# Preparing the expert stage inside the last attention group, and running the first expert's gate right behind the last values product

## The chip, the cores and the metric

One NeuronCore of a Trainium2 chip runs the whole program in one launch. The metric is the device time of that launch in microseconds (us). The engines are TensorE (PE, with its weight loads as PEld), VectorE (DVE), ScalarE (ACT), GpSimd (POOL) and the DMA issue queue of SyncE (SP). They run their own instruction lists and meet only at semaphores. TensorE has a granted clock, which the rows give as a share of full speed: 1.00 is 2.4 GHz and 0.50 is 1.2 GHz.

## The reference

Four transformer layers over 1024 tokens of width 256 in float32. Each layer takes the layer norm of x and adds an attention and a feed-forward branch of the same normed rows. The change lies in layer 2, between its attention and its mixture of experts:

```python
xn = _layernorm(x, axis=-1)
x = x + _L2_attn_ref(xn, w_qkv, w_out) + _L2_ffn_ref(xn, gate_w, w_gate, ...)

# attention: 16 heads of width 16, causal over 1024 tokens
attn = softmax(q @ k.T * scale, causal);  out = (attn @ v) @ w_out.T
# experts: 8 routed, 2 chosen per token, plus one shared expert of width 256
x1 = silu(xf @ w_gate[e].T);  x3 = xf @ w_up[e].T
routed = sum_e comb[:, e] * ((x1 * x3) @ w_down[e].T)
out = routed + sigmoid(xf @ se_gate_w.T) * shared

# layer 3 rounds its weights to -1, 0, 1 by their mean magnitude
gamma = mean(abs(w));  q = clip(round(w / (gamma + 1e-8)), -1, 1)
```

## The kernel before

All of x stays in SBUF, as do the weights of the layer at hand. Layer 2's attention handles the 16 heads in four groups of four (`GROUPS[2]`, the last is `LAST`). A group walks over eight key tiles `kt` of 128. For each tile PE makes the scores of the group's heads into the two banks of psA (one head per bank while kt is under 4, two heads of half width from then on), ACT takes their exponentials into Pr, POOL sets the part above the diagonal to zero, and PE multiplies the values with them into psO, one tile behind the scores. In every group but the last, PE also makes score products into psD for the row maxima of a later group, and DVE reduces them. At a group's end ACT copies psO to OT (`output`), PE transposes OT back to token rows (`output_transposes`), and DVE divides by the softmax sums into xn (`outputs`).

The expert stage needs float32 precision out of single-pass products, so each operand is cut into a high part and a low rest, and each product is made of three: high by high, high by low, low by high. The normed rows xnT (feature-major, two chunks) are cut by ACT into `x2_high` and by DVE into `x2_low`. The weights of one expert's gate and up side are one "piece" (m = 0 to 9: eight experts and two halves of the shared one). ACT cuts a piece's high part (`cut_piece`), POOL its low rest (`piece_low`), three pieces ahead on ACT. The trace shows `x2_high` as x_high and `x2_low` as x_low.

For each m PE then makes 12 products of 512 columns into psA (the gate, `features`) and 12 into two banks of psD and psO (the up side, `features_half`), ACT takes silu of the gate, POOL multiplies it with the routing weights (which SP broadcast from `d_cb` over Pr), and DVE multiplies with the up side into Qs, cuts the low rest of an earlier expert's hidden values, and rounds one piece of layer 3's weights (`quantise`). The rounding needs the sums of magnitudes (`magnitudes`, on DVE), which one small product with ones (`gsum`) adds up over the partitions.

No planner sets the order. Each engine's list is written out in its own function, and an engine that waits holds up all that stands behind it in its list. Units of psA and of the psD/psO banks are numbered (`A`, `DU`), and the semaphores a_filled, a_drained, d_filled and d_drained count through them.

Of the kernel before, what the change touches and what calls it, by code (L numbers as in the profile page):

```python
# [11 lines left out]
P = 128  # L12
# [122 lines left out]
def build(nc, ins, out):  # L135
    with ExitStack() as ctx:
# [82 lines left out]
        x2_high, x2_low = over("Ks", "x2_high", [P, DC, T], 5 * T), over("xnT", "x2_low", [P, DC, T])  # L219
# [8 lines left out]
        w3m_high, w3m_low = over("Ks", "w3m_high", [P, 4 * DC, D], 5 * T), over("Vh", "w3m_low", [P, 4 * DC, D])  # L228
# [86 lines left out]

        def piece(m):
            return pieces_k[:, m] if m < 6 else pieces_x[:, m - 6]
# [63 lines left out]
        def maxima_of(i):  # L381
# [11 lines left out]
            + [(f"att{i}", A_GROUP) for i in GROUPS[2]] + [("oT2", DC), ("gate2", E + DC)]  # L393
# [332 lines left out]
        def _(pool):  # L726
# [148 lines left out]
            for i in GROUPS[2]:  # L875
                for kt in range(NT):
                    mask_exponentials(i, kt)

# [7 lines left out]
            piece_low(0)  # L886
            piece_low(1)
            for e in range(E):
                if e > 0:
                    piece_low(e + 1)  # L890
                pool.wait_ge(comb_in[e], 16)
                pool.wait_ge(a_drained, A["oT2"] + e + 1)
                pool.tensor_tensor(gate[:, e % 2, :], gate[:, e % 2, :], slot(Pr, e), ALU.mult).then_inc(gated, 1)
# [15 lines left out]
        def _(act):  # L909
# [35 lines left out]

            def attention(groups):
                for i in groups:
                    for kt in range(NT):
# [190 lines left out]
            def cut_piece(m):  # L1139

                if m == E:
                    act.wait_ge(wsu_in, 16)
                for w, _, high_part in piece_sources(m):
                    op = act.activation(high_part, w, ACT.Copy)
                op.then_inc(piece_cut, 1)
# [59 lines left out]
        def _(dve):  # L1205
# [146 lines left out]
            def attention(groups):  # L1352
# [10 lines left out]
                for i in groups:  # L1363
                    nxt = i + 1 if i + 1 in groups else None
                    for kt in range(NT):
# [18 lines left out]
                if groups[0] > 0:  # L1384
                    magnitudes()
# [197 lines left out]
            for c in range(DC):  # L1583
                dve.wait_ge(x2_cut, c + 1)
                dve.tensor_tensor(x2_low[:, c, :], xnT[:, c, :], x2_high[:, c, :], ALU.subtract).then_inc(x2_split, 1)
# [17 lines left out]
            for m in range(E + DC):  # L1603
                if m < E:
                    dve.wait_ge(gated, m + 1)
                else:
                    dve.wait_ge(a_drained, A["oT2"] + m + 1)
# [8 lines left out]
                for half in range(2):  # L1616
                    gated_up(slot(Qs, m) if m < E else slot(Ks, m - E), gate[:, m % 2, :], half)
# [73 lines left out]
        def _(pe):  # L1691
# [193 lines left out]
            def attention(groups):  # L1885
# [287 lines left out]
            shared = lambda t: [(slot(Ks, m)[:, t], w_sd[:, m, :]) for m in range(DC)]  # L2173
# [131 lines left out]
```

## Time and profile before

| | us |
|---|---|
| median of 3 runs | 937.09 |
| lowest, highest | 931.89, 938.28 |
| the profiled execution's own time | 939.37 |
| its span | 937.7 |
| PE busy, share of the span | 848.1, 90% |
| DVE busy | 563.3, 60% |
| ACT busy | 387.6, 41% |
| POOL busy | 235.9, 25% |

The 1.67 us between the profiled execution's time and its span lie around the program. Busy shares are means over stages with different limits, and a stage has to be read from its own rows. A row of the timeline gives start, duration, engine, line, operation, output and inputs, the count of like instructions merged into it, and in square brackets how long the engine was idle before it and what ended that. A row of the chain of waits gives start, duration, engine, output, line and count.

### The profile page before, as it was taken

The page shows a single profiled execution, that of the slowest core. Times are in us where ns is not written, and L with a number is a line of the kernel's source. Part 1 is how long each engine was busy: PE and PEld are TensorE (multiplying, and loading weights), DVE is VectorE, ACT ScalarE, POOL GpSimd, SP SyncE. Part 2 cuts the span into 40 slices and gives each one's busy share as a digit, 9 for nine tenths or more (in the row PEclk, how much of TensorE's full clock was granted, in tenths as well). Part 3 has the DMA queues.
Part 4 walks back from the last instruction along what each step waited for, and adds up shares of the span by engine and source line. Part 5 has one row for each costly group of instructions (what it writes and reads, how often), then busy time and mean ns, then how long its engine had stood idle before and what let it go on. Part 6 is the DMA issues. An engine that isn't in the chain of part 4 may idle for free.

```text
span 937.7 us, 12052 instructions
## 1 busy us (share of the span) xinstructions
PE 848.1 (90%) x4835; PEld 500.3 (53%) x4835; DVE 563.3 (60%) x999; ACT 387.6 (41%) x477; POOL 235.9 (25%) x211
## 2 busy tenths in 40 slices
PE   8999989989998998997899998779999889989997
PEld 3555443444344434444478794523333248889776
DVE  4976747775777577226543544577777325974552
ACT  3732434445544554653433402215556763510240
POOL 4641312421141113613221101400111137810110
PEclk9889987999999999997989998868999989999999
DMA  6472186414631850203100003949000052000001
GB/s 185 90 248 56 68 145 116 104 55 84 119 80 53 143 151 1 74 4 117 41 1 1 1 1 138 141 103 119 2 1 1 1 201 80 0 1 1 0 1 45
DMA packets 35584, 64.99 MB, mean 69 GB/s; under 512 B 6164, under 2 KB 14908, under 8 KB 35460
## 3 DMA queue, kind: packets, MB, share of 16 engines
q1 hardware_dynamic: 34952, 64.08, 29.2%
q8 instruction: 38, 0.62, 0.3%
q10 hardware_dynamic: 576, 0.13, 0.1%
q14 instruction: 18, 0.15, 0.1%
HBM read 44.35 MB, written 16.29 MB: 65 GB/s over the span
## 4 chain that ended last, share of the span: by engine, by line
PE 66%; DVE 21%; ACT 5%; DMA 4%; issue 2%; POOL 2%; SPq 1%; DVEq 0%; ACTq 0%; POOLq 0%
PE psD L1715 11%; PE psA L1715 11%; PE psO L1853 10%; DVE mx L1291 10%; PE psD L1798 9%; PE psA L1816 8%; PE psO L1715 7%; PE psA L1815 3%; PE psD L1800 2%; ACT Pr L961 1%; DVE hid_low L1611 1%; PE psD L1867 1%; DMA Ks<-in_c_ones4b 1%; DVE x L1326 1%; POOL Pr L812 1%
## 5 line engine op out<-in xcount | busy, mean ns | idle before, releaser
L1291 DVE TENSOR_REDUCE mx<-psD 128x1 f32<-128x512 f32 (+3 forms) x418 | 259.7, 658 | 109.0 <-PE psD L1800 76.1
L961 ACT ACTIVATE Pr<-psA 128x1024 f32<-128x1024 f32 (+3 forms) x192 | 162.2, 865 | 177.2 <-PE psA L1816 176.6
L812 POOL TENSOR_SCALAR_AFFINE_SELECT Pr<-Pr 128x512 f32<-128x512 f32 x96 | 60.9, 635 | 401.1 <-ACT Pr L961 325.3
L966 ACT ACTIVATE Pr<-psA 128x1024 f32<-128x1024 f32 (+3 forms) x96 | 63.3, 702 | 59.5 <-PE psA L1816 59.2
L1853 PE MATMUL psO<-Pr,Vh 128*32 128x512 f32 (+3 forms) x768 | 80.8, 500 | 3.2 <-POOL Pr L812 2.6
L1815 PE MATMUL psA<-Qr,Kr 128*128 128x512 f32 (+3 forms) x192 | 74.7, 402 | 0.7 <-ACT xnT L921 0.7
L1800 PE MATMUL psD<-maskq,identb 128*128 128x128 bf16 x350 | 72.8, 232 | 0.0
L1798 PE MATMUL psD<-Kg,Qs 96*128 96x512 bf16 (+3 forms) x192 | 56.0, 334 | 11.5 <-DVE mx L1291 6.5
L1816 PE MATMUL psA<-Qr,Kr 113*128 113x512 f32 (+3 forms) x192 | 65.8, 349 | 0.0
L1798 PE MATMUL psD<-Kr,Qr 80*128 80x512 bf16 (+3 forms) x166 | 56.6, 370 | 4.7 <-DVE mx L1291 3.3
L1798 PE MATMUL psD<-Ks,Qs 96*128 96x512 bf16 (+3 forms) x166 | 54.7, 359 | 4.5 <-DVE mx L1291 3.7
L1816 PE MATMUL psA<-Qs,Ks 97*128 97x512 bf16 (+3 forms) x192 | 46.7, 337 | 5.3 <-ACT Pr L961 3.3
L1816 PE MATMUL psA<-Qs,Kg 97*128 97x512 bf16 (+3 forms) x192 | 47.7, 343 | 4.2 <-ACT Pr L961 1.8
L1798 PEld LDWEIGHTS psD<-Kg,Qs 96*128 96x128 bf16 x192 | 17.7, 97 | 61.7 <-DVE mx L1291 40.3
L1815 PEld LDWEIGHTS psA<-Qr,Kr 128*128 128x128 f32 x192 | 37.0, 193 | 14.7 <-ACT Pr L966 8.4
L1798 PEld LDWEIGHTS psD<-Kr,Qr 80*128 80x128 bf16 x166 | 17.5, 106 | 47.1 <-DVE mx L1291 36.3
L1798 PEld LDWEIGHTS psD<-Ks,Qs 96*128 96x128 bf16 x166 | 16.8, 103 | 47.2 <-DVE mx L1291 41.4
L1853 PE MATMUL psO<-Pr,Vg 128*32 128x512 f32 (+3 forms) x384 | 41.0, 506 | 0.1
L1800 PEld LDWEIGHTS psD<-maskq,identb 128*128 128x128 bf16 x350 | 36.5, 104 | 5.9 <-issue 3.0
L1816 PEld LDWEIGHTS psA<-Qr,Kr 113*128 113x128 f32 x192 | 36.9, 192 | 2.7 <-issue 0.7
L1396 DVE TENSOR_TENSOR x<-x,psD 128x512 f32<-128x512 f32 x11 | 7.6, 687 | 44.8 <-PE psD L1715 37.3
L934 ACT ACTIVATE ln<-ln 128x2 f32<-128x2 f32 (+1 forms) x11 | 2.2, 204 | 73.6 <-DVE ln L1240 73.6
(420 smaller groups left out, 1714.6 us busy)
## 6 DMA issues: line engine op xcount, KB each, us to landing
Qr<-d_qr SPq DMA_DIRECT2D x18, 512.0 KB, 11.2
d_qr<-WB SPq DMA_DIRECT2D x9, 512.0 KB, 4.1
Pr<-d_cb SPq DMA_DIRECT2D x8, 512.0 KB, 7.6
Qs<-d_gq SPq DMA_DIRECT2D x24, 128.0 KB, 4.1
Qs<-d_q SPq DMA_DIRECT2D x24, 128.0 KB
Ks<-d_k SPq DMA_DIRECT2D x24, 128.0 KB
Qr<-d_qn SPq DMA_DIRECT2D x18, 128.0 KB, 6.9
Kr<-d_kn SPq DMA_DIRECT2D x18, 128.0 KB, 7.8
```

Of the source, the lines that this page charges most:

```text
L812: pool.affine_select(out=block_, in_=block_, pattern=[[0, GH], [1, P]], compare_op=ALU.is_ge, fill=0.0, base=0, channel_multiplier=-1).the ...
L961: act.activation(place[:, h, q0:T], src[:, q0:T], ACT.Exp, scale=score_scale(i)).then_inc(a_drained, 1)
L966: act.activation(place[:, h:h + 2, q0:T], src[:, :, q0 - HALF:HALF], ACT.Exp, scale=score_scale(i)).then_inc(a_drained, 1)
L1291: dve.tensor_reduce(mx[:, j, part, h0:h0 + nh], src, AX, ALU.max).then_inc(d_drained, 1)
L1326: link(dve.tensor_tensor(xs, xs, otmp[:], ALU.add))
L1611: dve.tensor_tensor(hid2_low[:, e, :], slot(Qs, e), hid2_high[:, e, :], ALU.subtract).then_inc(hid2_split, 1)
L1715: op = pe.matmul(dst, lhsT, rhs, start=start and k == 0, stop=stop and k == len(terms) - 1)
L1798: op = pe.matmul(dst[:, k * w:(k + 1) * w], q, kk, start=True, stop=not diagonal)
L1800: op = pe.matmul(dst[:, (k + 1) * w - P:(k + 1) * w], identb[:], maskq[:], start=False, stop=True)
L1815: pe.matmul(out_, second[0], second[1](lo, (half + 1) * HALF), start=True, stop=False)
L1816: op = pe.matmul(out_, k, q(lo, (half + 1) * HALF), start=second is None, stop=not (diagonal and mask))
L1853: op = pe.matmul(psO[h * VW:(h + 1) * VW, lo:hi], values(i, kt, h), e, start=kt == 0, stop=kt == last_kt, tile_position=(0, h * VW), skip_ ...
```

## The change

Nothing is computed differently. The orders of four engines are rewritten around the end of layer 2's attention, and some tiles of that stage lie at other places in the buffer Ks.

- ACT cuts pieces 0, 1 and 2 behind the exponentials of key tiles 0, 1 and 2 of the last group, and the two chunks of `x2_high` behind those of key tiles 3 and 4. Before, all five stood behind the last group's copy of psO. The two copies of the transposed xn (`fT`) move behind the second expert's silu.
- POOL makes the low rests of pieces 0, 1 and 2 behind the masks of key tiles 1, 2 and 3, and starts the later ones one expert later.
- DVE calls `magnitudes` inside the last group, and makes `x2_low` behind it, ahead of the last `outputs`.
- PE makes the gate of expert 0 right behind the last values product, then the transposes of OT, then the gsum product, then the up side of expert 0. The 16 transposes of xn come between experts 1 and 2.
- `x2_high` and `w3m_high` lie at Ks places 0 and 1, the shared expert's hidden values at places 5 and 6. It was the other way round, because the last group's stack lies in places 6 and 7.

```diff
-        x2_high, x2_low = over("Ks", "x2_high", [P, DC, T], 5 * T), over("xnT", "x2_low", [P, DC, T])
+        x2_high, x2_low = over("Ks", "x2_high", [P, DC, T]), over("xnT", "x2_low", [P, DC, T])
+        def gate_filled(m):
+            return A["gate2 first"] - 1 + m if m < 2 else A["oT2"] + m - 1
-            + [(f"att{i}", A_GROUP) for i in GROUPS[2]] + [("oT2", DC), ("gate2", E + DC)]
+            + [(f"att{i}", A_GROUP) for i in GROUPS[2]] + [("gate2 first", 2), ("oT2", DC), ("gate2", E + DC - 2)]
...
-            piece_low(0)
-            piece_low(1)
+            for i in GROUPS[2]:
+                for kt in range(NT):
+                    mask_exponentials(i, kt)
+                    if i == LAST and kt in (1, 2, 3):
+                        piece_low(kt - 1)
             for e in range(E):
-                if e > 0:
+                if e > 1:
                     piece_low(e + 1)
...
+                        if i == LAST and kt < 3:
+                            cut_piece(kt)
+                        if i == LAST and 3 <= kt < 3 + DC:
+                            act.activation(x2_high[:, kt - 3, :], xnT[:, kt - 3, :], ACT.Copy).then_inc(x2_cut, 1)
...
-            act.wait_ge(a_filled, A[f"att{LAST}"])
-            for c in range(DC):
-                act.activation(x2_high[:, c, :], xnT[:, c, :], ACT.Copy).then_inc(x2_cut, 1)
-            for m in range(3):
-                cut_piece(m)
-            copy_units([fT[:, c, :] for c in range(DC)])
             for m in range(E + DC):
+                if m == 2:
+                    copy_units([fT[:, c, :] for c in range(DC)])
...
+                        if (i, kt) == (LAST, 1):
+                            magnitudes()
...
-                    magnitudes()
+                    for c in range(DC):
+                        dve.wait_ge(x2_cut, c + 1)
+                        dve.tensor_tensor(x2_low[:, c, :], xnT[:, c, :], x2_high[:, c, :], ALU.subtract).then_inc(x2_split, 1)
                     outputs(groups[-1])
...
                     values_product(*behind, (0, 1))
-                    output_transposes(groups[-1])
...
-            pe.wait_ge(gsum_ready, 1)
-            pe.matmul(d_unit()[:, 0:4], onesf[:], gam[:, 0:4], start=True, stop=True).then_inc(d_filled, 1)
-            pe.wait_ge(d_drained, DU[f"o{LAST}"])
-            transposed(xn)
             pe.wait_ge(x2_split, DC)
...
             for m in range(E + DC):
+                if m == 2:
+                    pe.wait_ge(d_drained, DU[f"o{LAST}"])
+                    transposed(xn)
                 pe.wait_ge(piece_split, m + 1)
                 features(weights2(m, 0), parts2, range(3 * DC))
+                if m == 0:
+                    output_transposes(LAST)
+                    pe.wait_ge(gsum_ready, 1)
+                    pe.matmul(d_unit()[:, 0:4], onesf[:], gam[:, 0:4], start=True, stop=True).then_inc(d_filled, 1)
```

The order of ACT from the last group's first exponentials on. L961 and L966 (in the changed kernel L976 and L981) are the exponentials of single heads and of pairs. L1144 (L958) cuts a piece, L1149 (L988) cuts xnT, L1022 (L1041) copies psO, and L921 copies the transposed xn. Before:

```order
L961 ACTIVATE Pr<-psA 128x1024 x4
L1022 ACTIVATE OT<-psO 128x1024
L961 ACTIVATE Pr<-psA 128x896 x4
L961 ACTIVATE Pr<-psA 128x768 x4
L961 ACTIVATE Pr<-psA 128x640 x4
L966 ACTIVATE Pr<-psA 128x2x512 x2
L966 ACTIVATE Pr<-psA 128x2x384 x2
L966 ACTIVATE Pr<-psA 128x2x256 x2
L966 ACTIVATE Pr<-psA 128x2x128 x2
L1022 ACTIVATE OT<-psO 128x1024
L1149 ACTIVATE x_high<-xnT 128x1024 x2
L1144 ACTIVATE pieces_k<-WA 128x512 x3
```

And now, at the same place of ACT's list:

```order
L1041 ACTIVATE OT<-psO 128x1024
L958 ACTIVATE pieces_k<-WA 128x512
L976 ACTIVATE Pr<-psA 128x896 x4
L958 ACTIVATE pieces_k<-WA 128x512
L976 ACTIVATE Pr<-psA 128x768 x4
L958 ACTIVATE pieces_k<-WA 128x512
L976 ACTIVATE Pr<-psA 128x640 x4
L988 ACTIVATE x_high<-xnT 128x1024
L981 ACTIVATE Pr<-psA 128x2x512 x2
L988 ACTIVATE x_high<-xnT 128x1024
L981 ACTIVATE Pr<-psA 128x2x384 x2
```

Five instructions that stood behind the last copy of psO now stand between exponentials. The order of PE from the last values products on, before (L1853 values, L1816 scores, L1867 transposes of OT, L2149 gsum, L1748 transposes of xn, L1715 gate and up):

```order
L1853 MATMUL psO<-Pr,Vh 32x256 x4
L1853 MATMUL psO<-Pr,Vh 32x128 x4
L1867 MATMUL psD<-identf,OT 128x128 x8
L2149 MATMUL psD<-gam,onesf 128x4
L1748 MATMUL psA<-identf,xn 128x128 x16
L1715 MATMUL psA<-x_high,pieces_k 128x512
L1715 MATMUL psA<-x_high,egu_low 128x512
```

And now, with each of these lines a few higher in number:

```order
L1861 MATMUL psO<-Pr,Vh 32x128 x4
L1723 MATMUL psA<-x_high,pieces_k 128x512
...
L1723 MATMUL psA<-x_low,pieces_k 128x512
L1875 MATMUL psD<-identf,OT 128x128 x8
L2172 MATMUL psD<-gam,onesf 128x4
L1723 MATMUL psD<-x_high,pieces_k 128x512
...
L1723 MATMUL psD<-x_low,pieces_k 128x512
L1756 MATMUL psA<-identf,xn 128x128 x16
L1723 MATMUL psA<-x_high,pieces_k 128x512
```

The 12 gate products of expert 0 now stand ahead of the transposes of OT, and the transposes of xn two experts later.

## Rows read from the trace of the kernel before

**Rows 1.** The page: engines' busy time, and the chain that ended last by engine.
```profile
PE 848.1 (90%) x4835; PEld 500.3 (53%) x4835; DVE 563.3 (60%) x999; ACT 387.6 (41%) x477; POOL 235.9 (25%) x211
PE 66%; DVE 21%; ACT 5%; DMA 4%; issue 2%; POOL 2%; SPq 1%; DVEq 0%; ACTq 0%; POOLq 0%
```

**Rows 2.** Chain of waits from the last masks to expert 0's gate.
```profile
759.25 0.64 POOL Pr L812
759.94 0.47 PE psO L1853 x8
760.43 1.03 ACT OT L1022
761.51 1.97 PE psD L1867 x8
...
764.43 0.57 PE psD L2149 x2
```

**Rows 3.** PE's timeline: a group's OT transposes at full clock, then the same stretch.
```profile
743.20 1.04 PE L1867 MATMUL psD<-identf,OT 128*128 128x128 f32 x8
764.43 0.56 PE L2149 MATMUL psD<-gam,onesf 128*128 128x4 f32 x2 [0.97 <-DVE xn L1321]
764.85 3.66 PE L1748 MATMUL psA<-identf,xn 128*128 128x128 f32 x16
768.66 0.50 PE L1715 MATMUL psA<-x_high,pieces_k 128*128 128x512 f32 x1 [0.15 <-DVE x_low L1585]
```

**Rows 4.** Windows: busy PE, PEld, DVE, ACT, POOL, then granted clock, DMA share, GB/s.
```profile
614.80:638.70 23.90, 19.54 (x72) 7.22 (x70) 15.72 (x29) 5.65 (x6) 0.00 (x0) 0.50 0.44 81
740.00:760.00 20.00, 17.05 (x136) 5.14 (x140) 6.57 (x9) 14.51 (x21) 4.44 (x7) 1.00 0.00 1
758.20:761.60 3.40, 1.50 (x22) 0.57 (x22) 0.00 (x0) 1.83 (x4) 0.95 (x2) 0.99 0.38 99
767.00:768.00 1.00, 1.00 (x7) 1.00 (x6) 1.00 (x1) 0.86 (x1) 0.53 (x1) 0.50 1.01 311
768.00:769.00 1.00, 0.84 (x5) 0.40 (x3) 0.93 (x4) 0.46 (x1) 0.00 (x0) 0.81 1.02 410
800.00:820.00 20.00, 20.00 (x88) 16.27 (x87) 19.79 (x18) 11.54 (x15) 16.88 (x9) 1.00 0.00 0
```

**Rows 5.** ACT's timeline in and behind the last group.
```profile
744.66 1.51 ACT L961 ACTIVATE Pr<-psA 128x768 f32<-128x768 f32 x2 [0.34 <-PE psA L1816]
751.82 0.70 ACT L961 ACTIVATE Pr<-psA 128x640 f32<-128x640 f32 x1 [0.67 <-PE psA L1816]
755.09 2.73 ACT L966 ACTIVATE Pr<-psA 128x768 f32<-128x768 f32 x4 [0.74 <-PE psA L1816]
758.52 0.66 ACT L966 ACTIVATE Pr<-psA 128x256 f32<-128x256 f32 x2 [0.70 <-PE psA L1816]
761.35 1.99 ACT L1149 ACTIVATE x_high<-xnT 128x1024 fp32r<-128x1024 f32 x2
763.24 1.66 ACT L1144 ACTIVATE pieces_k<-WA 128x512 fp32r<-128x512 f32 x3
```

**Rows 6.** POOL's timeline: a mask, and the low rests of pieces.
```profile
752.59 0.63 POOL L812 TENSOR_SCALAR_AFFINE_SELECT Pr<-Pr 128x512 f32<-128x512 f32 x1 [3.25 <-ACT Pr L961]
775.26 1.32 POOL L883 TENSOR_TENSOR egu_low<-WA,pieces_k 128x512 fp32r<-128x512 f32 x1
```

**Rows 7.** DVE's timeline: magnitudes, the low rests of xnT, experts 3 and 7.
```profile
745.48 4.79 DVE L1347 TENSOR_REDUCE gam<-WB 128x1 f32<-128x1408 f32 x3
765.18 3.43 DVE L1585 TENSOR_TENSOR x_low<-xnT,x_high 128x1024 fp32r<-128x1024 f32 x2
792.75 0.69 DVE L1403 TENSOR_TENSOR Qs<-psO,gate 128x512 f32<-128x512 f32 x1 [2.36 <-POOL gate L893]
825.43 1.22 DVE L1611 TENSOR_TENSOR hid_low<-Qs,hid_high 128x1024 fp32r<-128x1024 f32 x1
```

**Rows 8.** PE's timeline: the first product behind the last expert's up side.
```profile
826.86 2.04 PE L1715 MATMUL psD<-WA,fT 128*128 128x256 f32 x4 [2.47 <-issue]
```

More of the change, by code:

```diff
@@ L225, in build @@
         sg_low, su_low = over("WA", "sg_low", [P, DC, D], 6 * T), over("OT", "su_low", [P, DC, D])
-        w3m_high, w3m_low = over("Ks", "w3m_high", [P, 4 * DC, D], 5 * T), over("Vh", "w3m_low", [P, 4 * DC, D])
+        w3m_high, w3m_low = over("Ks", "w3m_high", [P, 4 * DC, D]), over("Vh", "w3m_low", [P, 4 * DC, D])
         W3q = over("WB", "W3q", [P, WB.shape[1]])
@@ L314, in tile_cols, with shared_place @@
             return slice(j * P, (j + 1) * P)
+        def gate_filled(m):
+            return A["gate2 first"] - 1 + m if m < 2 else A["oT2"] + m - 1
+        def shared_place(m):
+            return slot(Ks, 5 + m)
         def piece(m):
@@ L874, in _ @@
             split(6, A["xnT2"] + 4, done=late_split_done)
-            for i in GROUPS[2]:
-                for kt in range(NT):
-                    mask_exponentials(i, kt)
             def piece_low(m):
@@ L884, in piece_low @@
                 op.then_inc(piece_split, 1)
-            piece_low(0)
-            piece_low(1)
+            for i in GROUPS[2]:
[3 more added lines that the diff above has]
+                        piece_low(kt - 1)
             for e in range(E):
-                if e > 0:
+                if e > 1:
                     piece_low(e + 1)
                 pool.wait_ge(comb_in[e], 16)
-                pool.wait_ge(a_drained, A["oT2"] + e + 1)
+                pool.wait_ge(a_drained, gate_filled(e))
                 pool.tensor_tensor(gate[:, e % 2, :], gate[:, e % 2, :], slot(Pr, e), ALU.mult).then_inc(gated, 1)
@@ L944, in value_units, with cut_piece @@
                     op.then_inc(a_drained, 1)
+            def cut_piece(m):
+                if m == E:
+                    act.wait_ge(wsu_in, 16)
+                for w, _, high_part in piece_sources(m):
+                    op = act.activation(high_part, w, ACT.Copy)
+                op.then_inc(piece_cut, 1)
             def attention(groups):
@@ L1137, in _ @@
             attention(GROUPS[2])
[L1139 to L1145, printed above, removed]
-            act.wait_ge(a_filled, A[f"att{LAST}"])
-            for c in range(DC):
-                act.activation(x2_high[:, c, :], xnT[:, c, :], ACT.Copy).then_inc(x2_cut, 1)
-            for m in range(3):
-                cut_piece(m)
-            copy_units([fT[:, c, :] for c in range(DC)])
             for m in range(E + DC):
+                if m == 2:
+                    copy_units([fT[:, c, :] for c in range(DC)])
                 src = take()
@@ L1582, in _ @@
             dve.tensor_copy(gam[:, 4:8], src[:, 0:4]).then_inc(d_drained, 1)
-            for c in range(DC):
-                dve.wait_ge(x2_cut, c + 1)
-                dve.tensor_tensor(x2_low[:, c, :], xnT[:, c, :], x2_high[:, c, :], ALU.subtract).then_inc(x2_split, 1)
             at("gsum")
@@ L1606, in _ @@
                 else:
-                    dve.wait_ge(a_drained, A["oT2"] + m + 1)
+                    dve.wait_ge(a_drained, gate_filled(m))
                 def hidden2_low(e):
@@ L1616, in _ @@
                 for half in range(2):
-                    gated_up(slot(Qs, m) if m < E else slot(Ks, m - E), gate[:, m % 2, :], half)
+                    gated_up(slot(Qs, m) if m < E else shared_place(m - E), gate[:, m % 2, :], half)
                 if DC <= m <= E:
@@ L2172, in _ @@
                                                 (hid2_low[:, e, t], w))])
-            shared = lambda t: [(slot(Ks, m)[:, t], w_sd[:, m, :]) for m in range(DC)]
+            shared = lambda t: [(shared_place(m)[:, t], w_sd[:, m, :]) for m in range(DC)]
             for u in range(NT // 2):
```

## The prediction

> **What bounds the kernel now.** I read the page first: PE is busy 90% of the span and carries 66% of the chain that ended last [rows 1]. So only what shortens or unblocks PE's list can pay. Then I followed the chain of waits at the place of the change [rows 2]. The last mask releases the last values product, which ends at 760.41 us. ACT copies psO in 1.03 us, PE transposes OT in 1.97 us, DVE divides, and the gsum product starts at 764.43. PE's timeline gives the rest [rows 3]: the 16 transposes of xn take 3.66 us, and expert 0's gate starts at 768.66. From the last values product to the first gate product pass 768.66 - 760.41 = 8.25 us, in which PE waits 1.10 us for the copy, 0.95 us for DVE's division, and 0.15 us at the end for `x2_low`.
>
> The windows add what the timeline hides [rows 4]. The granted clock is 1.00 up to 761.5 and 0.50 (1.2 GHz) from there to about 768.5. Ahead of the fall PE was busy 1.50 of 3.40 us. Ahead of the rise it had been busy without a break since 764.4. The price of the low clock shows in like work: eight transposes of OT take 1.04 us at full clock and 1.97 us here [rows 2, 3].
>
> **PE's list.** The gate's 12 products per expert are the same before and after, so they cost nothing as such. What changes is what stands beside them. I write the new list from the last values product to the start of expert 2 and leave out experts 0 and 1 themselves.
> - Copy of psO: 1.10 us before. Now it lies under expert 0's gate, 12 products that need xnT and weights only. 0. The cover is some 2.8 us long (768.66 to 771.5 by the spacing of 0.23 us), against 1.03 us for the copy.
> - Transposes of OT: 1.97 us at half clock before, about 1.1 us if the clock stays full.
> - DVE's division: 0.95 us before and now. It is not hidden. The gsum product takes a bank that waits for both halves of the division, and the up side of expert 0 stands behind it in the same list. I count it in full.
> - gsum: 0.4 before, 0.4 now.
> - Transposes of xn: 3.66 us at half clock plus the 0.15 us wait, now 16 x 0.14 = 2.3 us at full clock.
> Now 1.1 + 0.95 + 0.4 + 2.3 = 4.75 us, against 8.25 us: 3.5 us less, of which 1.25 are waits and about 2.25 the clock.
>
> **ACT's list** is where it is paid back. Three cuts of pieces take 1.66 us and two cuts of xnT 1.99 us [rows 5], 3.65 us in all. Before, they stood behind the last exponentials, under waits that PE had anyway. Now they stand between exponentials, in a group where ACT was busy 14.51 of 20 us and PE, ACT and POOL hand each other every tile [rows 4]. ACT's idle times there are 0.3 to 0.7 us before each batch [rows 5]. I walk through them.
> - A piece's cut is 0.55 us behind a batch of four single exponentials. The next tile's first scores are ready at once, so its first exponential is 0.5 us late. But PE waits next for the mask of the tile before, then makes two values products, and the last of the four exponentials waits for PE, not for ACT. The late start is absorbed but for about 0.3 us, and the same slack takes all three cuts: 0.3 us together.
> - A cut of xnT is 1.0 us. The first stands behind key tile 3 and the second behind key tile 4, where a tile has only two batches. The idle times are 0.74 us in front of tile 5 and none between the batches of tiles 5 and 6. There PE's values product of tile 4 waits for a mask that waits for the second, now late, exponential. Of 2.0 us about 1.4 us come through.
> Together 1.7 us later at the last values product. The bounds are 0.3 us (if only what I see at the pieces comes through) and 3.65 us (nothing absorbed).
>
> **POOL and DVE.** A low rest takes 1.32 us [rows 6] and stands behind a mask whose successor is 3 to 4 us away at tiles 1 and 2, and some 2 us at tile 3. Hidden, and if it were not, the mask of tile 4 would be late by under 0.5 us. `x2_low` took 3.43 us for two beside POOL's low rests, against 1.22 us for one alike operation later [rows 7]. In the group it can start when ACT has cut a chunk, near 754 and 757, and is done before the last values product. 0, and its cover is the last three tiles. The magnitudes change nothing: they began at 745.48 [rows 7] right behind the division for the group before, and that is still what stands ahead of them. That part of the change does not move an instruction.
>
> **SP and the routing weights.** Its eight broadcasts wait for the last two values products as before. Expert 0's silu is now ready 8 us earlier relative to them, so POOL's multiplication may wait for the first. DVE has its product to do only after the up side, some 5 us after the gate, so PE isn't held. The loads behind them (the shared up weights, layer 3's) go out after the division, 1 to 3 us later, and are needed some 40 us on.
>
> **Behind the change.** PE's pace sets experts 0 to 3. From expert 3 on DVE is behind, waiting once more for POOL at 792.75 [rows 7] and then hardly: it is busy 19.79 us of the 20 from 800 on [rows 4]. DVE's last low rest ends at 826.65, and PE, idle for 2.47 us, goes on at 826.86 [rows 7, 8]. So what PE gains must reach DVE. It does, since DVE's wait at 792.75 goes back over POOL and ACT to expert 3's gate, and that comes as much earlier as PE's list is shorter. Nothing in DVE's or POOL's work from there on changes.
>
> **The sum.** -3.5 + 1.7 = -1.8 us. The profiled execution took 939.37 us, hence 937.6 us on its scale. It lies 2.3 us above the median of the three runs, 937.09 us. On the median's scale the forecast is 937.09 - 1.8 = 935.3 us.
>
> **A rule weighed.** The clock rose at about 768.5 while PE had made nothing but gsum's product and transposes since 764.4 [rows 3, 4]. Transposes thus held it busy enough here.
> The Trainium skill says, in "TensorE: Matmul & The Clock Gate" under Part 4 on PE-mode transposes, that a transpose doesn't count as PE-busy in the same way and that the full clock does not engage for it. The trace disagrees: the granted clock went from 0.50 to 1.00 at the end of 16 of them.
>
> **Rivals.**
> 1. *The clock falls around the gate all the same, briefly.* For: the last tiles now hold 1.4 us more idle PE time than before, and in them the fall was prepared. Against: the copy's 1.10 us of idleness is gone, and dense products follow. A low stretch half as long as the one before, 3.5 us, costs half of itself, 1.7 us. Then -0.1 us: 937.0 on the median's scale.
> 2. *Slower: the low stretch comes at the last values products and lasts as long as before.* The place is expert 0's gate and up side, which ran at full clock before and would now run at half. The 7.0 us of low clock cost 3.5 us, on work that never stood in it. The sum is -3.5 + 1.7 + 3.5 = +1.7 us, 938.8. It decides once more than 3.6 us of dense work fall into the low clock.
> 3. *ACT's cuts come through in full.* 3.65 instead of 1.7: +0.15 us, 937.2. For it speaks that the chain of waits passes ACT at nearly every tile. Against, that at tiles 0 to 2 the fourth exponential waits for PE [rows 5].
> 4. *The transposes of xn between experts 1 and 2 pull the clock down.* As idle time they would be a hole of 2.3 us between dense products, and expert 2 would run 3.5 us at half clock, which costs 1.7 us: 937.0. The Trainium skill's sentence on transposes, above, would have it so. The rise at 768.5 speaks against it.
> 5. *All is absorbed by ACT's idle time and the clock stays up:* -3.2 us, 933.9.
>
> **How the numbers follow.** The forecast (a gain of 1 to 3 us) 45%, rival 1 20%, rival 2 10%, rival 3 10%, rival 4 3%, rival 5 12%. None of them comes to 1% of the time, 9.4 us, which is about what a measurement of this kernel can tell from no change. What can exceed them lies outside: the three runs spread over 6.4 us, and one stretch of 24 us at half clock, 614.80 to 638.70 [rows 4], lies where the change does not reach, with PE busy 19.54 us of it. If it were shorter in some runs and not in others, as I take it to be, that alone gives up to some 8 us. The cases reach from 933.9 to 938.8. With the runs' own spread of 3 to 4 us on either side the range is 930.5 to 941.5. Faster by over 1% 4%, within 1% 94%, slower by over 1% 2%.
>
> **What would show it.** Right: PE goes from the last values product to the gate in under 0.1 us; behind the gate stand the transposes of OT, about 0.95 us idle, gsum; the last group lasts 1.7 us longer with ACT's idle times gone from tile 4 on; the clock reads 1.00 from the gate to expert 2; 16 transposes of xn take 2.3 us. Wrong: a clock of 0.50 in expert 0, a mask of the last tiles that waits for a low rest, or a PE that waits longer than 2.47 us ahead of the down products, since then the gain was lost between DVE and PE.

## The result, and the profile after

The changed kernel takes 929.38 us (median of 22 executions, 923.54 to 940.12). The kernel before, in executions made beside it, takes 932.73 us (22 executions, 930.16 to 940.09). The ratio is 0.9956, interval 0.9936 to 0.9976: 4.1 us faster, between 2.2 and 6.0 us. Ratios and pooled means leave out every execution over 1.5% above the fastest of its kernel, here two of the changed kernel (938.02 and 940.12 us) and none of before, and with these two kept in the medians are 3.35 us apart. The forecast was 935.3 us, a gain of 1.8 us. The measured time lies below the stated range (930.5 to 941.5), and the gain by the ratio is over twice the forecast. "Within 1%" was right.

The profiled execution after took 929.51 us, with a span of 927.8 us: 9.9 us less than the span before. Only part of that is the change. The copy of psO in the last group's first tile, ahead of every moved instruction, began at 739.13 us before and at 732.91 us after. So 6.2 us were gone before the change could act. I therefore measure the stretch from that copy to the first product behind the experts: 739.13 to 826.86 is 87.73 us before, 732.91 to 818.45 is 85.54 us after. That is 2.19 us less, and the rest of the 9.9 us (1.5 us) lies behind it.

The chain of waits of the changed kernel, against [rows 2] (start, duration, engine, output, line, count):

```profile
754.30 0.65 POOL Pr L820
...
754.99 0.43 PE psO L1861 x8
755.42 2.97 PE psA L1723 x12
```

The copy of psO is off the chain: the gate (L1723) follows the last values product at once. PE's timeline there, against [rows 3] (idle time and its releaser in brackets). First the last values product of the kernel before, which ends at 760.37 by this view (760.41 by the chain of waits):

```profile
759.94 0.43 PE L1853 MATMUL psO<-Pr,Vh 128*32 128x128 f32 x8 [0.72 <-POOL Pr L812]
```

And the changed kernel:

```profile
754.99 0.43 PE L1861 MATMUL psO<-Pr,Vh 128*32 128x128 f32 x8 [0.83 <-POOL Pr L820]
758.23 1.03 PE L1875 MATMUL psD<-identf,OT 128*128 128x128 f32 x8
760.48 0.35 PE L2172 MATMUL psD<-gam,onesf 128*128 128x4 f32 x2 [1.21 <-DVE xn L1328]
769.13 1.91 PE L1756 MATMUL psA<-identf,xn 128*128 128x128 f32 x16
771.38 0.48 PE L1723 MATMUL psA<-x_high,pieces_k 128*128 128x512 f32 x1 [0.34 <-POOL egu_low L887]
```

The transposes of OT take 1.03 us, the wait for the division 1.21, the transposes of xn 1.91, and 0.34 us of idle time stand behind those. The bracket of the last row names POOL's low rest of piece 3, which expert 2's gate does not need. What this gate needs is the bank of psA that the first half of the transposed xn lay in, and ACT copied that out from 770.21 on, in about 1.0 us. The windows of the same stretch, against [rows 4] (busy PE, PEld, DVE, ACT, POOL, then granted clock, DMA share, GB/s):

```profile
755.40:758.40 3.00, 3.00 (x17) 2.42 (x15) 0.00 (x0) 2.31 (x2) 0.00 (x0) 1.00 0.96 274
761.00:771.00 10.00, 10.00 (x52) 8.19 (x50) 5.09 (x11) 2.34 (x3) 4.25 (x3) 1.00 1.02 367
```

The clock stays at 1.00 where it had been 0.50 for 7 us. ACT's timeline shows what was paid for it, against [rows 5]:

```profile
742.53 0.62 ACT L958 ACTIVATE pieces_k<-WA 128x512 fp32r<-128x512 f32 x1
746.43 1.05 ACT L988 ACTIVATE x_high<-xnT 128x1024 fp32r<-128x1024 f32 x1
747.37 1.93 ACT L981 ACTIVATE Pr<-psA 128x1024 f32<-128x1024 f32 x2
749.18 1.07 ACT L988 ACTIVATE x_high<-xnT 128x1024 fp32r<-128x1024 f32 x1
750.13 2.60 ACT L981 ACTIVATE Pr<-psA 128x768 f32<-128x768 f32 x4
```

From 746.43 to 752.7 ACT never rests. From the first tile's copy of psO to the last one pass 22.58 us, against 21.30 us before (739.13 to 760.43, [rows 2]): the five cuts cost 1.28 us. POOL's masks show where. Counted from the first tile's copy of psO, the mask of key tile 3 came at 13.46 us before (752.59, [rows 6]) and at 13.69 after (746.60), so the three pieces cost 0.23 us. The mask of key tile 4, behind the first cut of xnT, came at 15.29 us before (754.42) and at 16.47 after (749.38):

```profile
754.42 0.63 POOL L812 TENSOR_SCALAR_AFFINE_SELECT Pr<-Pr 128x512 f32<-128x512 f32 x1 [1.20 <-ACT Pr L966]
749.38 0.69 POOL L820 TENSOR_SCALAR_AFFINE_SELECT Pr<-Pr 128x512 f32<-128x512 f32 x1 [0.88 <-ACT Pr L981]
```

So the first cut of xnT makes 0.95 of the 1.28 us, and the second adds 0.1. DVE made the low rests of xnT in the group:

```profile
747.51 2.06 DVE L1396 TENSOR_TENSOR x_low<-xnT,x_high 128x1024 fp32r<-128x1024 f32 x1 [2.78 <-ACT x_high L988]
750.28 1.23 DVE L1396 TENSOR_TENSOR x_low<-xnT,x_high 128x1024 fp32r<-128x1024 f32 x1 [0.71 <-ACT x_high L988]
```

The first took 2.06 us beside POOL's low rest of piece 2 (747.21 to 748.50), the second 1.23 with POOL idle. The second ends 3.8 us ahead of the gate, the first 5.8 us.

### The profile page after: what moved, and what is told of

Read it like the earlier page. It is cut to its first block, busy times and chain, and to the rows that moved or that the text cites. A ratio compares the mean times of both kernels' runs of the same rounds, so it can differ in the third digit from the quotient of the medians.

```text
span 927.8 us, 12052 instructions
## 1 busy us (share of the span) xinstructions
PE 840.1 (91%) x4835; PEld 494.5 (53%) x4835; DVE 563.2 (61%) x999; ACT 387.1 (42%) x477; POOL 235.0 (25%) x211
## 4 chain that ended last, share of the span: by engine, by line
PE 67%; DVE 21%; ACT 5%; POOL 2%; DMA 2%; issue 2%; SPq 1%; ACTq 0%; DVEq 0%; POOLq 0%
PE psD L1723 11%; PE psA L1723 11%; PE psO L1861 10%; DVE mx L1298 10%; PE psD L1806 9%; PE psA L1824 8%; PE psO L1723 7%; PE psA L1823 3%; PE psD L1808 2%; ACT Pr L976 1%; DVE hid_low L1619 1%; PE psO L2020 1%; PE psD L1875 1%; DVE x L1333 1%; ACT Pr L981 1%
## 5 line engine op out<-in xcount | busy, mean ns | idle before, releaser
L976 ACT ACTIVATE Pr<-psA 128x1024 f32<-128x1024 f32 (+3 forms) x192 | 162.0, 866 | 173.2 <-PE psA L1824 172.6
L981 ACT ACTIVATE Pr<-psA 128x1024 f32<-128x1024 f32 (+3 forms) x96 | 63.3, 703 | 58.7 <-PE psA L1824 58.5
L1808 PE MATMUL psD<-maskq,identb 128*128 128x128 bf16 x350 | 71.7, 229 | 0.0
```

The costliest lines, as they stand in the source:

```text
L976: act.activation(place[:, h, q0:T], src[:, q0:T], ACT.Exp, scale=score_scale(i)).then_inc(a_drained, 1)
L981: act.activation(place[:, h:h + 2, q0:T], src[:, :, q0 - HALF:HALF], ACT.Exp, scale=score_scale(i)).then_inc(a_drained, 1)
L1808: op = pe.matmul(dst[:, (k + 1) * w - P:(k + 1) * w], identb[:], maskq[:], start=False, stop=True)
```

## The experiments

Twelve runs of ten kernels were made, in three batches of four. Each batch had a chip of its own and 35 executions of the kernel before beside it. "The stretch" below is the one just defined: from the copy of psO in the last group's first tile to the first product behind the experts (before 87.73, after 85.54 us). A whole execution scatters by several us from one to the next, so the profiles' stretches tell the mechanisms apart, and the timed executions give the totals.

**Is it the clock? Products that nobody reads in PE's two waits.**

`fill_waits(4)` makes 4 products of 512 columns, identb by identb, into a free bank of psA:

```diff
                     values_product(*behind, (0, 1))
+                    fill_waits(4)
                     output_transposes(groups[-1])
+                    fill_waits(4)
```

> The kernel before, with eight products that nobody reads (512 columns each) in the two waits of PE between the last values product and gsum: four ahead of the transposes of OT, four behind them. No order changes. Theory 1 (the low clock behind the last group comes from PE's waits there): the granted clock stays at 1.00 from 761 to 769, the transposes of OT take 1.1 us and those of xn 2.3 us, and the program is 1.5 to 2.5 us faster than before. Theory 2 (the clock at this place falls for reasons upstream of it and the fall is only sometimes there): the stretch is as slow as in the profile of before or was fast already in most runs, and the program takes the same time within 1 us.

Measured 932.61 us, ratio 0.9996 (0.9968 to 1.0025): no gain. Yet the clock did stay up, as PE's timeline of this kernel shows:

```profile
753.17 1.09 PE L1867 MATMUL psD<-identf,OT 128*128 128x128 f32 x8 [0.17 <-ACT OT L1022]
755.70 1.94 PE L1748 MATMUL psA<-identf,xn 128*128 128x128 f32 x16
760.23 0.80 PE L1715 MATMUL psA<-x_high,pieces_k 128*128 128x512 f32 x1 [2.59 <-DVE x_low L1585]
```

And its windows (granted clock third from the end):

```profile
752.00:760.00 8.00, 5.11 (x38) 3.43 (x34) 5.42 (x7) 7.65 (x9) 3.49 (x2) 1.00 0.84 332
760.00:763.00 3.00, 2.77 (x7) 2.19 (x8) 0.76 (x5) 0.04 (x1) 0.00 (x0) 0.51 1.01 403
```

Both sets of transposes ran at full clock, and then PE waited 2.59 us for the low rests of xnT. From the last values product (752.04) to the gate it took 8.19 us, as against 8.29 before in the same view. The shorter transposes only made the wait longer. Worse, the new wait brought a low clock of its own, and this one fell on dense products: 59.66 us from the gate to the down products, against 58.20. The stretch is 89.10 us. Theory 1 was right on the clock and wrong on the gain, and theory 2 had the time right for another reason than its own. In the kernel before two things bounded the gate at nearly the same time, PE's slow transposes and the preparation of x2. The 0.15 us of waiting in [rows 3] hid the second.

**The preparation alone, with PE's old order.** Here ACT, POOL and DVE run as in the changed kernel, but PE makes OT's transposes, gsum and xn's transposes ahead of the gate. The same lines are gone from the loop over the experts, and ACT copies fT ahead of that loop again.

```diff
...
+            output_transposes(LAST)
+            pe.wait_ge(gsum_ready, 1)
+            pe.matmul(d_unit()[:, 0:4], onesf[:], gam[:, 0:4], start=True, stop=True).then_inc(d_filled, 1)
+            pe.wait_ge(d_drained, DU[f"o{LAST}"])
+            transposed(xn)
             pe.wait_ge(x2_split, DC)
```

> The changed kernel with PE's old order: ACT, POOL and DVE prepare x2 and three pieces inside the last group, but PE makes the transposes of OT, gsum and the transposes of xn ahead of expert 0's gate, as before. Theory 1 (PE's order makes the gain, the preparation costs): 1.2 us for ACT's cuts, less the 0.15 us wait for x2_low, is 1.0 us slower than before, and 3 us slower than the changed kernel. Theory 2 (preparing early makes the gain by itself, because DVE and ACT are clear behind the group): 1 to 4 us faster than before.

Measured 931.57 us, ratio 0.9998 (0.9965 to 1.0031): no change that can be told. The interval leaves room for theory 1's loss of 1 us and for a gain of up to 3 us alike, so the profile has to decide:

```profile
754.87 0.40 PE L2156 MATMUL psD<-gam,onesf 128*128 128x4 f32 x2 [1.22 <-DVE xn L1327]
755.13 3.56 PE L1755 MATMUL psA<-identf,xn 128*128 128x128 f32 x16
758.44 0.48 PE L1722 MATMUL psA<-x_high,pieces_k 128*128 128x512 f32 x1
```

From the last values product (751.43) to the gate pass 7.01 us, 1.28 less than before, while the group got longer by 1.28. The stretch is 87.70 us, against 87.73. The transposes of xn still ran at half clock. By the stretch both theories missed: preparing early gives back what it costs, and neither gains nor loses.

**Both of them, without the new order of PE.**

> The early preparation with PE's old order, and the eight products that nobody reads in PE's two waits, as in the filled kernel before. The filled kernel kept its clock but got to the gate no sooner, 8.2 us, since it waited 2.6 us for the low rests of xnT; the early preparation alone took 7.0 us at half clock. Theory 1 (either of the two hides the other: the clock pays only once the low rests are out of the way): 5.3 to 5.8 us from the last values product to the gate, 1.2 to 1.7 us faster than early preparation alone. Rival (the clock falls later, in the gates, as it did in the filled kernel): 5.5 us to the gate, but over 59.5 us from there to the down products, and no gain.

Measured 935.37 us, ratio 1.0012 (0.9980 to 1.0044). The gate came 5.94 us after the last values product, just above theory 1's 5.3 to 5.8: with the low rests out of the way, the clock does pay, 1.07 us against the preparation alone (theory 1 had 1.2 to 1.7). The gain did not reach the end. A low clock fell into the last group itself this time:

```profile
738.50:742.00 3.50, 3.31 (x12) 0.44 (x12) 0.00 (x0) 2.96 (x4) 0.62 (x1) 0.52 0.00 0
```

The group took 23.54 us from copy to copy instead of 22.58, and the stretch was 87.76 us. The forecast of a faster program failed. Neither theory had a fall ahead of the place.

**The kernel before and the changed kernel again.**

> The kernel before, once more, for a second profile of the place and for the granted clock of each timed execution. Theory 1 (the low clock behind the last group comes in every execution, but begins at another point of PE's work in each): a stretch at 0.50 between the last values product and expert 1 again, and 8.2 us from the last values product to expert 0's gate whatever the clock does, since the low rests of xnT are ready no sooner; from the gate to the down products 58.2 us where the clock is up again by then, up to 59.7 us where it isn't. Theory 2 (the gain beyond 2.2 us is an accident of the executions): nothing of the kind, the same 87.7 us from the copy of psO in the last group to the down products as in the first profile.

> The kernel before, a third profile and more executions. From the copy of psO in the last group to the down products it took 87.7 and 87.6 us in two profiles, with 6.8 us of low clock behind the last values product in both. Theory 1: the same again, 87.6 to 89 us. Theory 2 (the two profiles hit a rare case): no low clock there.

> The changed kernel, once more. Theory 1: no low clock between the last values product and the end of the experts, 85.5 us from the copy of psO in the last group to the down products as in the first profile, and 2.5 to 4.5 us faster than before in the timed executions. Theory 2: a gain of under 2.5 us in the timed executions.

> The changed kernel, a third profile. Theory 1 (the change takes 2.2 us out of the stretch, and the rest of what the executions show is the clock elsewhere): 85.5 us, or 86.5 where a low stretch of 3.4 us falls into the last group, and all executions of before and of the changed kernel taken together 2 to 3.5 us apart. Theory 2 (the change gains 4 us or more, as the first comparison had it): over 4 us in these executions too.

The kernel before took 932.37 and 931.87 us, the changed one 931.44 and 928.74 us. The stretches before are 87.60 and 89.89 us, beside the first profile's 87.73. After, they are 86.51 and 85.72, beside 85.54. The second profile of before has the low clock at the place again and 8.2 us to the gate, but with 87.60 us it tells the two theories of its run apart in nothing else. The third lies above the 87.6 to 89 us forecast for it. It shows what the first could not:

```profile
758.45 1.09 PE L1867 MATMUL psD<-identf,OT 128*128 128x128 f32 x8 [1.14 <-ACT OT L1022]
761.18 3.65 PE L1748 MATMUL psA<-identf,xn 128*128 128x128 f32 x16
765.53 0.80 PE L1715 MATMUL psA<-x_high,pieces_k 128*128 128x512 f32 x1 [0.69 <-DVE x_low L1585]
```

That was PE's timeline; these are the windows over the start of expert 0:

```profile
765.00:769.00 4.00, 3.47 (x8) 2.83 (x9) 1.05 (x5) 2.18 (x2) 0.00 (x0) 0.50 1.02 405
769.00:771.00 2.00, 2.00 (x8) 1.54 (x8) 0.00 (x0) 0.36 (x1) 0.00 (x0) 0.75 1.07 370
```

Here the low clock did not end with the transposes. It held until about 770, over the first 4 us of expert 0's dense products, and the way from the gate to the down products took 60.43 us instead of 58.2. The transposes of OT ran at full clock in this profile (1.09 us), and the gate still came no sooner, 8.22 us behind the last values product: PE waited 0.69 us for the low rests instead of 0.15. That is the second bound once more, without any edit. All three profiles of before have a low clock behind the last values product. Two of them end it just where the gate begins, the third 4 us later. None of the three profiles after has one there. Of these, the second has a low stretch inside the last group, as the kernel with both of the above had:

```profile
737.50:741.00 3.50, 3.21 (x12) 0.48 (x12) 0.00 (x0) 3.07 (x5) 0.63 (x1) 0.54 0.00 0
```

It begins at the copy of psO in the first tile, ahead of the first instruction that moved, so the change did not bring it about. It lengthened the group by 0.96 us (23.54 for 22.58), and so the stretch to 86.51 us.

The means of the stretches are 88.41 us before and 85.92 us after: 2.5 us. The executions of the three batches, with those of the changed kernel's first comparison, give 933.55 us before (mean of 127) and 929.88 us after (mean of 44), 3.7 us apart, within 1.2 us either way. In the two batches that had both kernels it is 3.0 us, within 1.5. The two batches differ. The first gives 2.5 us (ratio 0.9973, 0.9944 to 1.0001), at the edge between its theories, with a stretch of 86.51 us for the 85.5 forecast. The second gives 4.9 us (0.9948, 0.9915 to 0.9981): theory 2 of that run, over 4 us, came true for its executions, and theory 1 for its stretch (85.72 us). The pooled 3.7 us lie just above theory 1's 2 to 3.5.

What the executions have beyond the stretch lies outside it. The six profiles, cut at the copy of psO in the last group's first tile and at the first product behind the experts (us, and in brackets the time at half clock, summed over windows of 1 us):

| profile | ahead | the stretch | behind |
|---|---|---|---|
| before, first | 739.1 (95.6) | 87.7 (7.3) | 110.8 (3.0) |
| before, second | 739.1 (95.6) | 87.6 (6.9) | 111.0 (5.1) |
| before, third | 736.1 (88.8) | 89.9 (10.2) | 109.3 (1.5) |
| after, first | 732.9 (85.3) | 85.5 (0.0) | 109.4 (1.6) |
| after, second | 737.4 (95.6) | 86.5 (3.4) | 110.8 (3.4) |
| after, third | 732.2 (71.7) | 85.7 (0.0) | 109.4 (1.8) |

Nothing that moved stands ahead of the stretch, yet the time ahead of it runs from 732.2 to 739.1 us, by and large the longer the more of it is at half clock. The first and the third profile of the changed kernel had less low clock there than any of before, and what that gives them is luck of the executions and not the change.

Each execution also lists its mean granted clock. Twice the missing share, times the span, is the time it spent at half clock: 93.5 us before and 83.5 us after. From one execution of a kernel to another, 1 us more of it took 0.35 us more. At that price 10 us would be 3.5 us, nearly all of the measured gain, but the price does not hold between kernels. The filled kernel had 86.5 us at half clock, 7 us less than before, and its mean is 933.2 us, 0.3 us less. So this is a correlation and not a split by cause: where the low clock lies beside another bound, taking it away gains nothing.

**What is left in the changed order: expert 1's gate ahead of gsum.**

```diff
                 if m == 0:
                     output_transposes(LAST)
+                    pe.wait_ge(piece_split, 2)
+                    features(weights2(1, 0), parts2, range(3 * DC))
                     pe.wait_ge(gsum_ready, 1)
```

> The changed kernel with expert 1's gate made behind the transposes of OT and ahead of gsum, so that it covers DVE's division. Theory 1 (the division is not hidden in the changed kernel and costs the path 1.2 us, PE's idle time ahead of gsum in its trace): 1.2 us faster than the changed kernel, PE idle under 0.1 us ahead of gsum. Rival (what PE gains here is lost again at the end of the experts, where DVE's chain ends and PE is idle 2.46 us): same time as the changed kernel within 0.3 us, and PE's idle time ahead of the down products over 3 us.

Measured 929.01 us, ratio 0.9954 (0.9923 to 0.9985), no different in time from the changed kernel within the scatter. The profile shows the gain:

```profile
765.38 1.03 PE L1875 MATMUL psD<-identf,OT 128*128 128x128 f32 x8
769.03 0.28 PE L2175 MATMUL psD<-gam,onesf 128*128 128x4 f32 x2
```

No idle time ahead of gsum. The stretch is 84.06 us, 1.5 less than in the changed kernel, of which the division's wait is 1.2, and PE waits 2.46 us ahead of the down products as before. By the profile the rival (lost again in DVE's chain) is out. The timed executions alone could not have told it from theory 1.

**ACT's five cuts one group earlier.**

```diff
-                        if i == LAST and kt < 3:
+                        if i == LAST - 1 and kt < 3:
                             cut_piece(kt)
-                        if i == LAST and 3 <= kt < 3 + DC:
+                        if i == LAST - 1 and 3 <= kt < 3 + DC:
```

> The changed kernel with ACT's five cuts (three pieces, two chunks of xnT) one group earlier, in the group before the last, where PE also makes score products for the row maxima. Theory 1 (the cuts cost 1.2 us in the last group, where ACT is at nearly every step of the chain, and less where PE and DVE set the pace): the last group takes 1.2 us less than in the changed kernel, the group before it 0 to 0.7 us more, in sum 0.5 to 1.2 us faster than the changed kernel. Rival (ACT is as tight in every group): no gain, the 1.2 us are only moved one group ahead.

Measured 927.65 us, ratio 0.9958 (0.9934 to 0.9981). The cuts run in the group before:

```profile
699.67 0.63 ACT L958 ACTIVATE pieces_k<-WA 128x512 fp32r<-128x512 f32 x1
716.62 1.05 ACT L988 ACTIVATE x_high<-xnT 128x1024 fp32r<-128x1024 f32 x1
```

That group takes 31.10 us from copy to copy, against 31.11 in the changed kernel and before. The last one takes 21.57 us, against 22.58 in the changed kernel and 21.30 before. The rival (only moved ahead) is out: in a group where PE also makes score products and DVE reduces them the cuts are free. The last group gets back 1.01 of its 1.28 us. The other 0.27 is a new cost. Up to key tile 3 the group now runs as before. DVE's low rests of xnT then lie beside the mask of that tile, which takes 0.88 us for 0.63, and PE waits for it:

```profile
741.38 2.34 DVE L1396 TENSOR_TENSOR x_low<-xnT,x_high 128x1024 fp32r<-128x1024 f32 x2
743.33 0.88 POOL L820 TENSOR_SCALAR_AFFINE_SELECT Pr<-Pr 128x512 f32<-128x512 f32 x1 [2.02 <-ACT Pr L976]
744.27 1.28 PE L1861 MATMUL psO<-Pr,Vh 128*32 128x128 f32 x16 [0.35 <-POOL Pr L820]
```

That the low rests slow the mask is read from their overlap, and no run moved them alone. The stretch is 84.66 us, 0.9 us less than in the changed kernel and within theory 1's 0.5 to 1.2.

**Both edits, and the rounding later.**

> The changed kernel with both edits, expert 1's gate ahead of gsum and ACT's five cuts one group earlier. Between them they gave 1.5 and 0.9 us in the stretch from the copy of psO in the last group to the down products. Theory 1 (the two costs are apart from each other): 2.4 us less than the changed kernel in that stretch, less what the group before loses, and 1.5 to 2.4 us faster than the changed kernel in time. Rival (behind a shorter PE list DVE's chain sets the end): 1.5 us or less, and PE waits more than 2.5 us ahead of the down products.

> The changed kernel with DVE's rounding of the ninth weight piece (0.35 and 0.48 us) moved behind the low rest of expert 7's hidden values, which PE waits for ahead of the down products. Theory 1 (DVE's chain sets the end of the experts, PE is idle 2.46 us there): PE's idle time falls by 0.8 to 0.9 us, and the program by as much. Rival (the wait goes over to ACT or POOL, which make the other operands): idle time falls by under 0.3 us.

> All three edits together: expert 1's gate ahead of gsum, ACT's cuts one group earlier, the rounding later. Theory 1: from the copy of psO in the last group to the down products 82.2 us, against 83.1 without the third edit, 85.5 in the changed kernel and 87.7 before; 3 to 7 us faster than before in time. Rival (DVE's chain of the last experts takes the gain back): over 83 us.

The rounding is moved like this in DVE's list:

```diff
                 if DC <= m <= E:
                     hidden2_low(m - DC)
+                if m == E + 1:
+                    quantise(*pieces[E])
...
-                if m < len(pieces):
+                if m != E and m < len(pieces):
                     quantise(*pieces[m])
```

The two edits add up: 83.10 us for the stretch, 2.4 less than the changed kernel. The time of that kernel, 932.54 us with a ratio of 0.9970 (0.9936 to 1.0003), doesn't show it: the changed kernel took 931.44 us in the same batch, so the forecast of 1.5 to 2.4 us in time failed. The rounding moved behind the low rest of expert 7 takes PE's wait from 2.40 to 1.49 us and the stretch from 85.72 (the changed kernel in the same batch) to 84.82. Its time again doesn't show it. With 933.39 us (ratio 0.9985, 0.9953 to 1.0017) its median is even 4.65 us above the changed kernel's in that batch, with overlapping intervals. The program did not get faster by as much as the wait fell, as theory 1 had it, as far as 12 executions can tell. All three together, the window behind the last values product first:

```profile
756.00:771.00 15.00, 14.67 (x83) 12.08 (x84) 7.81 (x16) 6.74 (x8) 6.07 (x3) 1.00 0.98 358
```

And PE's timeline ahead of the down products:

```profile
816.99 1.10 PE L1725 MATMUL psD<-WA,fT 128*128 128x256 f32 x4 [1.56 <-issue]
```

PE is busy 14.67 of the 15 us behind the last values product. The stretch is 82.14 us, and the kernel takes 924.60 us, ratio 0.9905 (0.9867 to 0.9942). By the ratio it beats the kernel before by 8.9 us (5.4 to 12.4), and the medians of all executions are 8.2 us apart. Its stretch is 5.6 us shorter than the first profile's and 6.3 us shorter than the mean of three. Against the changed kernel of its own batch (928.74 us) it is 4.1 us ahead by the medians, for 3.6 us in the stretch.

## Why the prediction was wrong, by its own steps

Two terms failed. The base, 937.09 us, stood 4.4 us too high, and the gain of 1.8 us was too small. In it the low clock was priced at 2.25 us by one profile, where another shows 2.2 us more, and ACT's cuts at 1.7 us, where 1.28 were measured. Whether these two terms are all of it stays open. Of the 5.9 us between the forecast (935.3) and the measured median (929.38) the base makes 4.4 and the gain 1.5 (3.35 between the medians, for 1.8).

**What bounds the kernel now: half right.** The 8.25 us from the last values product to the gate, and the 2.25 us that the transposes took longer at the low clock, were read correctly. What failed is taking the 0.15 us wait for `x2_low` as the weight of the preparation. It was a second bound, hidden just under the first: with the clock kept up PE waited 2.59 us for it and gained 0.1 us. The sum did not suffer, because the change removes both at once.

**PE's list: right.** I had 4.75 us for what stands beside the gates of experts 0 and 1. From the last values product (755.42) to expert 2's gate (771.38) pass 15.96 us, less 11.1 us for two experts at the spacing before: 4.9 us. Within it the division's wait was 1.21 us for 0.95, the transposes of xn took 1.91 for 2.3, and I had not listed the 0.34 us of idle time behind them, for ACT's copy. These misses cancel, which is luck.

**ACT's list: right in kind, too dear.** The cuts cost 1.28 us (22.58 - 21.30) for 1.7. The pieces took 0.23 us for 0.3, the cuts of xnT 1.05 for 1.4, so it is the term of xnT that was too large: its first cut came through nearly whole (0.95), its second hardly (0.1). The bounds 0.3 and 3.65 us held, and with them rivals 3 and 5 (everything comes through, everything is absorbed) are out.

**POOL, DVE, SP: right,** except that `x2_low` did not run alone. The first took 2.06 us beside POOL's low rest of piece 2, without harm.

**Behind the change: right.** What PE gained reached the down products: 3.4 us less on PE's list and 1.28 more in the group make 2.1 of the 2.19 us of the stretch. PE's wait there stayed at 2.4 to 2.5 us in every kernel, until the rounding was moved.

**The sum: 1.8 us for 2.2 us in the same pair of profiles.** The difference is ACT's term. The timed gain is 4.1 us (2.2 to 6.0), or 3.7 us over the pooled ones. What the forecast lacks is in rival 2, seen from the wrong side. I asked whether the low clock could reach dense products in the changed kernel, and gave it 10%. The kernel before does that in some executions: 60.43 us from gate to down products in its third profile, 2.2 us more than in the first. I priced the kernel before by one profile, in which the low stretch happened to end where the gate begins. The change removes that case too, in the profiles at hand: in all eight profiles of kernels with the new order of PE the clock is 1.00 over the 16 us behind the last values product. With all six profiles the stretches differ by 2.5 us. What the executions show beyond that, 1.2 us of the pooled 3.7 or 0.5 us of the 3.0 in the batches with both kernels, stays open. Both intervals (2.5 to 4.9 and 1.5 to 4.5 us) allow that nothing is left to explain, and the table above shows how much the time ahead of the stretch moves by itself.

**The base: wrong.** I added the gain to 937.09 us, the median of three executions. Nineteen more of the same kernel brought it to 932.73 us. From there the forecast would have been 930.9 us, inside the range. I had named the spread of 6.4 us, and then trusted its middle. The range took 3.4 us of that spread below the cases and only 2.7 above them (938.8 to 941.5), not the 3 to 4 on either side that I wrote.

**The rule weighed.** In the third profile after, the windows from the last values product to expert 2 read:

```profile
754.70:771.40 16.70, 15.15 (x77) 12.40 (x78) 7.58 (x17) 7.29 (x8) 6.00 (x3) 1.00 0.94 329
```

Eight transposes and later sixteen stand in that stretch between dense products, and the clock stays at 1.00. Rival 4 did not come. The Trainium skill's sentence in "TensorE: Matmul & The Clock Gate", Part 4, that a transpose doesn't count as PE-busy in the same way, would have made this place a hole. Here it was none, while behind the filled kernel's wait of 2.59 us the clock did fall. The rise at 768.5, on which I leaned, is weaker evidence: it comes at the end of the 16 transposes in the first two profiles of before and with the preparation alone. In the third profile of before the 16 transposes took 3.65 us as well, and the clock rose only at about 770, behind some 4.4 us of dense products.

## What to carry to other kernels

A wait of 0.15 us can be the visible end of a second bound as long as the first, here 8.2 us. Before costing a change, follow the other input of the waiting instruction back to where it started. And price a low clock by more than one profile: where it falls differs from one execution to the next. In one profile of this kernel it lay under slow transposes beside another bound, in another it took 2.2 us on the dense work behind them. Look at what sets the pace in the group that work is moved into: the same five cuts lengthened the last group by 1.28 us and the one before by nothing.

## What the runs showed of the hardware

- Keeping TensorE busy with products that nobody reads kept its clock at 1.00 through two waits of about 1 us. But a low clock then came at the end of the next wait (2.59 us), where it cost 1.5 us of dense work. With that wait gone (5.94 us to the gate instead of 7.01) the filling paid at the place.
- From one execution of a kernel to another, 1 us of half clock went with 0.35 us of time, and not 0.5. Part of it probably lies under waits for other engines, as in the filled kernel; no run separates the parts.
- PE's clock was 0.50 over the 16 transposes of xn in three profiles of before and rose at their end in two, and stayed at 1.00 through 16 transposes between dense products in all three profiles after.
- Four kernels whose stretches are 0.9 to 2.4 us shorter than the changed kernel's could not be told from it in 12 executions each. A change of 2 us in this program has to be read from the stretch, and a stretch from several profiles.
